# Index chunks handled in pairs, low parts of the down weights subtracted on VectorE, and a new order of every engine's work

## The edit

- Index chunks are cast, spilled, replicated and XORed two at a time (17 pairs, the last of one chunk). A features slot holds a pair's XOR for one mask; TensorE decodes chunk by chunk out of it.
- Buffers: 3 raw pairs where 2 raw chunks were, 2 pairs of codes where 4 chunks were, 3 replicated pairs where 4 chunks were, 7 features slots of double size where 8 were.
- For chunks 22 to 32 (down) there is no remainder matmul and no low cast: VectorE subtracts the high part from the PSUM bank and writes the low part.
- All orders are new. The first letters of the load queue (SP) were `abcAcacAAbcaCbbgghAACa` and are `acbagbgbbhhcaaAAAicilA` (a: x, b: attention weights, c, g, h, i: small constants, A: an index chunk, C: a replicate). TensorE's (PE) string has its decodes (letter D before, x after) at other places: 12 decodes stood ahead of the last step of the first projections (I), 8 do now; 100 stood ahead of the first gate product (~), 104 do now.
- The program is built with a dynamic DMA scratch size of 2048.

```diff
-RING = 8
-REPS = 4
-CODES = 4
+DMA_SCRATCH = 2048
+RAW = 3
+RING = 7
+REPS = 3
+CODES = 2
+DIRECT_FROM = 22
...
 MERGE = {
     "SP": (
-        "abcAcacAAbcaCbbgghAACahAniClACinnhCAjmnklAAjmACjlCACjmACAklCCmAooCkAAoCkCCAAoAApACACCACpACACCACCAACCACACCACACC"
-        "Cff"
+        "acbagbgbbhhcaaAAAicilAcAAjmCljACAjjCAlhAnAAlnAAmmCkknmnACACAokkCAAoAAACCoApAoAAACACAACApACCCACCff"
     ),
     "Pool": (
-        "qqqNOqMNMONMONMO22228@@@@8@@@@::ddddddddddd"
+        "qqqNqMONMONOMNOM22228@@@@8@@@@::ddddddddddd"
     ),
     "Activation": (
-        "BCvsuBCvsuBvsvCwBCEBLKJCBuGsCBJLKEEuzJKLBCRGBCGTJKzRBTECBCLEGXRGBCTEXCBzGRXETGzEXBECCBB4BC4CG4G4EGBCEGEB?CCEGB"
-        "(_CEG_B(*_BG*_({{{{*|(ECC-*B-G--BECEGGBEB?CCGECG___(_E{{{*({|GE*BGEG<EC>G<>E~dBC~~BddEG~~Gd~dBCEEGG~CdBBEE~CCB"
-        "dGd~GdCEGE~~dGEdEGG"
+        "svuvwvsvuLKJsBCsuLJKBCuBCzJRKELTEBGzCJzLKGRTEXBGRETzCEBGXRGETCXBGCEXBE44BG4CGCE4GEBGCEBCGE?GEEBG__(_G_*C({{{{("
+        "*|*E-(-*G-BE-CGEGEBG?EGE(G__E_(_{{{{**|GEGEE<<>>EC~BE~CBddC~d~~dBEEd~Ed~~EdCd~d~~EdEdE"
     ),
     "DVE": (
-        "qrqHvurqvDrDDvDuvwDDDDqNMrDuDDDDyDDPMNzDDu}MSPNDDDMNSVDPDDDDVDDYSPDzVYDDDSDzDDYVDDzDY012DD0D1D23D053DD1201532D"
-        "D35D5DD7D8DDDD9DD##@$[[%#]&]^$[D^D$%]#%&[^$D]D{D^&%D{}DD&DD,D,-D,-D-,555-D5DD7D8DDDD9DD##@@@@@$[%[][^]]&[^$]^D"
-        "{{{^%DDD&{DDDDDD,D.D/,:.D;D/D:DD;DD>DD>dddDDDdddDDDDDDDdDDDDDDDdDDDDDDdDDdDDDDDDdDff"
+        "qrvuqvrwvvqruNqMHyruMPNDDDDuMNDSPDzDDDMDNSVPDDVYSPDzVYDSzzDDYV}YDDDD012D0312D30512D0351253DD5D7D8DD9DD#@#[$][$"
+        "]^%[%^]&#[^&#]$^D{%{DD&D$D%,&,-}-5,D5-,5-D5D78DDD9D##$@@@@@%$[[]%&]D[[]^^]D^D{{{&^{DDDD,,..//::GGGGGGGGGGGGGGG"
+        "GGGGGGGGD;D;G>>ddDDdDDDGDDGdGdDGdDDDGdGDddddDDGDDGGff"
     ),
     "PE": (
-        "tItIDDDItDIFDDDDIIIIDDDDtIIIIQFFIIIIQUDDDDDDDDWUFFQDDDDDDDWUFQWDDDDFUDDWDDDZZZZFFDDDDDDDF6DDFDDDD!FDDDDDDDF)FD"
-        "D`)DD`D``)|++)+F+DDDDDDFD6FDDDDDF!DDDDFD``DD`)D`|)F+DDDDDF+DDDDFDDD=FDDDD=DDDFdd~~~d~d~~~FddeeDDDDDDDDeFFd~eeD"
-        "DDDDDDDF~d~d~FDDDDDDDDdeFdeFDDDDDDDDFeeFee"
+        "tIItIIIIItItIIIIQxxxxxxxxIFIIIQFUxxxxxxxUWFQxxxxxWUFQFxxxxxxWUxxFWxxxxZZZZFFxxxxxxFxxxx6FxxxxFxx!xFxxxxxxFxxxx"
+        "F``)xx``)|+)++x)xF+xxxFxxxxF6xxxxxFx!xxFxxxxFxxx``F)`xx`)|++xxxxFxxxxxxxxx==xxxx~~ddd~d~de~~xxxxxxxxxxxxxxxx~e"
+        "ddee~edee~ddd~~xxxxxxxxxxxxeeee"
     ),
 }
...
+def chunks_of(j):
+    return range(2 * j, min(2 * j + 2, CHUNKS))
+
+
+def pair_columns(j):
+    return sum(chunk_columns(k) for k in chunks_of(j))
+
+
+def taken(g):
+    j, m = divmod(g, GROUPS)
+    return GROUPS * chunks_of(j)[-1] + m + 1
+
+
+def direct(k):
+    return k >= DIRECT_FROM
+
+
+def lows(k):
+    return sum(direct(i) == direct(k) for i in range(k + 1))
...
             def load_idx(k):
-                if k >= 2:
-                    sp.wait_ge(compact_ready, k - 1)
-                dst = idx_raw[:, k % 2, 0:chunk_columns(k)]
+                j, i = divmod(k, 2)
+                columns = chunk_columns(k)
+                if j >= RAW:
+                    sp.wait_ge(compact_ready, j - RAW + 1)
+                dst = idx_raw[:, j % RAW, columns * i:columns * i + columns]
                 if k < GU_CHUNKS:
                     u, w = k // 2, k % 2
                     sp.dma_start(dst.rearrange("p (k n) -> p k n", k=KD),
-                                 (gidx, uidx)[w].rearrange("(k p) n -> p k n", p=P)[:, :, P * u:P * u + WIDTH[u]]).then_inc(idx_in[k % 2], 16)
+                                 (gidx, uidx)[w].rearrange("(k p) n -> p k n", p=P)[:, :, P * u:P * u + WIDTH[u]]).then_inc(idx_in[j % RAW], 16)
                 else:
                     o = k - GU_CHUNKS
-                    sp.dma_start(dst, didx[P * o:P * o + P, :]).then_inc(idx_in[k % 2], 16)
-
-
-            def replicate(k):
-                sp.wait_ge(spilled[k % CODES], 16 * (k // CODES + 1))
-                if k >= REPS:
-                    sp.wait_ge(features_ready, GROUPS * (k - REPS + 1))
-                columns = QUARTERS * chunk_columns(k)
-                sp.dma_start(idx_rep[:, k % REPS, 0:columns // 2].bitcast(U8),
-                             idx_scr[k, :, 0:columns].unsqueeze(1).broadcast_to([R, QUARTERS, columns])).then_inc(rep_in[k % REPS], 16)
+                    sp.dma_start(dst, didx[P * o:P * o + P, :]).then_inc(idx_in[j % RAW], 16)
+
+
+            def replicate(j):
+                sp.wait_ge(spilled[j % CODES], 16 * (j // CODES + 1))
+                if j >= REPS:
+                    sp.wait_ge(features_ready, GROUPS * (j - REPS + 1))
+                columns = QUARTERS * pair_columns(j)
+                sp.dma_start(idx_rep[:, j % REPS, 0:columns // 2].bitcast(U8),
+                             idx_scr[j, :, 0:columns].unsqueeze(1).broadcast_to([R, QUARTERS, columns])).then_inc(rep_in[j % REPS], 16)
...
                 elif kind == "compact":
 
-                    act.wait_ge(idx_in[b % 2], 16 * (b // 2 + 1))
+                    loads = sum(len(chunks_of(j)) for j in range(b % RAW, b + 1, RAW))
+                    act.wait_ge(idx_in[b % RAW], 16 * loads)
                     if b >= CODES:
                         act.wait_ge(spilled[b % CODES], 16 * (b // CODES))
-                    columns = chunk_columns(b)
-                    nc.scalar.activation(idx_code[:, b % CODES, 0:columns], idx_raw[:, b % 2, 0:columns], ACT.Copy,
+                    columns = pair_columns(b)
+                    nc.scalar.activation(idx_code[:, b % CODES, 0:columns], idx_raw[:, b % RAW, 0:columns], ACT.Copy,
                                          scale=float(1 << CODE_SHIFT)).then_inc(compact_ready, 1)
                 elif kind == "spill":
                     act.wait_ge(compact_ready, b + 1)
-                    columns = chunk_columns(b)
+                    columns = pair_columns(b)
                     act.dma_start(idx_scr[b, :, 0:QUARTERS * columns].rearrange("r (q n) -> r q n", q=QUARTERS),
                                   idx_code[:, b % CODES, 0:columns]).then_inc(spilled[b % CODES], 16)
-                elif kind in ("high", "low"):
+                elif kind in ("high", "low") and not (kind == "low" and direct(b)):
 
                     part = ("high", "low").index(kind)
                     dst, rows, _ = weight_target(b, part)
                     if part == 0:
                         act.wait_ge(features_used, GROUPS * (b + 1))
                     else:
-                        act.wait_ge(remainder_ready, b + 1)
+                        act.wait_ge(remainder_ready, lows(b))
                     src = cb[0:rows, b % 2, 0:chunk_columns(b)]
                     if b < GU_CHUNKS:
                         src = src.rearrange("p (k n) -> p k n", k=KD)
-                    nc.scalar.activation(dst, src, ACT.Copy).then_inc((weight_hi, weight_lo)[part], 1)
+                    nc.scalar.activation(dst, src, ACT.Copy).then_inc((weight_hi, weight_lo[0])[part], 1)
...
-                        dve.wait_ge(features_used, g - RING + 1)
-                    words = QUARTERS * chunk_columns(b) // 2
+                        dve.wait_ge(features_used, taken(g - RING))
+                    words = QUARTERS * pair_columns(b) // 2
                     V.tensor_scalar(features[:, g % RING, 0:words], idx_rep[:, b % REPS, 0:words], flip_sb[:, m:m + 1], None,
                                     ALU.bitwise_xor).then_inc(features_ready, 1)
...
+                elif kind == "low" and direct(b):
+                    dst, rows, _ = weight_target(b, 1)
+                    src = cb[0:rows, b % 2, 0:chunk_columns(b)]
+                    if b < GU_CHUNKS:
+                        src = src.rearrange("p (k n) -> p k n", k=KD)
+                    dve.wait_ge(weight_hi, b + 1)
+                    V.tensor_tensor(dst, src, weight_target(b, 0)[0], ALU.subtract).then_inc(weight_lo[1], 1)
...
             def decode(k, m):
-                columns, slot = chunk_columns(k), features[:, (GROUPS * k + m) % RING, :].bitcast(F8)
+                j, i = divmod(k, 2)
+                columns, pair, slot = chunk_columns(k), pair_columns(j), features[:, (GROUPS * j + m) % RING, :].bitcast(F8)
                 for part in range(2):
                     for q in range(QUARTERS):
                         last = T.matmul(cb[R * q:R * q + R, k % 2, 0:columns], table[:, part, m, :],
-                                        slot[:, columns * q:columns * q + columns],
+                                        slot[:, pair * q + columns * i:pair * q + columns * i + columns],
                                         start=m == 0 and part == 0, stop=m == GROUPS - 1 and part == 1)
                 return last
 
@@ -960,19 +994,21 @@
                     last = T.transpose(dst[:, P * k:P * k + P], cols[:, k:k + 1].broadcast_to([P, P]), id32[:])
                 return last
 
+            def wait_low(k):
+                pe.wait_ge(weight_lo[direct(k)], lows(k))
+
             def step(kind, b, m):
                 n = TILES * b + m + 1
-                if kind == "features":
-
```

(41 more changed lines are left out.)

## The program it belongs to

```python
x = x + attention(layernorm(x))           # Wq, Wk, Wv, Wo of 512 columns
x = x + quantised_expert(layernorm(x), fside, ctx)
h = layernorm(x)
gate = einsum("bsh,oh->bso", h, lut[gate_idx])    # 1376 x 512 indices, int32
up   = einsum("bsh,oh->bso", h, lut[up_idx])      # 1376 x 512
h    = silu(gate) * up
x = x + einsum("bsh,oh->bso", h, lut[down_idx])   # 512 x 1376
```

## The kernel as it stood

| what | value |
|---|---|
| time, median of 3 runs | 220.03 us (217.93 to 223.21) |
| profiled execution: its own time | 220.19 us |
| profiled execution: span of core 3 | 218.3 us (cores 209.3 to 218.3); the page below is core 2, 217.4 us |
| PE busy | 187.0 us, 86% |
| DVE busy | 146.8 us, 68% |
| ACT busy | 111.8 us, 51% |
| POOL busy | 61.2 us, 28% |

### One profiled run, no edit

The page is one execution under the profiler, slowest core; times in us unless marked ns, Lnnn a source line. Parts: engine busy times, 40 slices in busy tenths (PEclk is TensorE's granted clock), DMA queues, the critical chain, the costliest instruction groups (busy, mean ns, idle before and its releaser), DMA issues.

```text
span 217.4 us, 5498 instructions; the slowest of 8 cores (209.3 to 218.3 us)
## 1 busy us (share of the span) xinstructions
PE 187.0 (86%) x2223; PEld 99.8 (46%) x2225; DVE 146.8 (68%) x333; ACT 111.8 (51%) x203; POOL 61.2 (28%) x55
## 2 busy tenths in 40 slices
PE   0068799999969899986958988799999999999993
PEld 0023334444544654432423634353788646585541
DVE  2256795999985863999999999999323425070512
ACT  2452884384726564165469956877153324422440
POOL 5002049799993000130350003203021201021110
PEclk9999999999988999999999999999999999999999
DMA  6699588939370867855275856224035033022002
GB/s 166 163 235 269 167 240 221 265 85 301 96 238 16 205 113 259 185 173 144 59 214 147 205 155 182 66 79 157 3 93 115 13 98 109 27 96 63 0 0 96
DMA packets 33442, 29.99 MB, mean 138 GB/s; under 512 B 8391, under 2 KB 24392, under 8 KB 33418
## 3 DMA queue, kind: packets, MB, share of 16 engines
q1 hardware_dynamic: 28666, 27.52, 46.1%
q10 hardware_dynamic: 4752, 2.13, 3.5%
HBM read 26.46 MB, written 3.18 MB: 136 GB/s over the span
## 4 chain that ended last, share of the span: by engine, by line
PE 52%; DVE 24%; DMA 12%; issue 5%; SPq 3%; ACT 2%; POOL 0%; DVEq 0%; ACTq 0%
PE fb L944 18%; PE cb L952 16%; PE qb L944 6%; DVE features L716 6%; DMA region<-wqkv 4%; DMA home<-wo 3%; DMA idx_raw<-gidx 3%; DVE small L870 3%; PE cb L979 2%; PE fb L1022 2%; PE qb L1033 2%; PE qb L1044 2%; DVE small L809 2%; DMA idx_scr<-idx_code 1%; DVE home L823 1%
## 5 line engine op out<-in xcount | busy, mean ns | idle before, releaser
L952 PE MATMUL cb<-features,table 128*32 128x512 fp8e5 (+1 forms) x1056 | 63.7, 380 | 3.0 <-ACT up_l L568 2.4
L716 DVE TENSOR_SCALAR features<-idx_rep,flip_sb 128x1024 uint16<-128x1024 uint16 (+1 forms) x132 | 58.9, 489 | 3.4 <-PE cb L952 2.9
L952 PEld LDWEIGHTS cb<-features,table 128*32 128x32 f16 x1056 | 25.3, 97 | 35.0 <-issue 9.8
L568 ACT ACTIVATE down<-cb 128x512 f16<-128x512 f32 (+1 forms) x22 | 12.6, 592 | 27.0 <-PE cb L952 14.0
L924 DVE TENSOR_TENSOR sil<-sil,fb 128x256 f32<-128x256 f32 (+1 forms) x11 | 4.6, 419 | 31.5 <-PE fb L944 18.1
L944 PE MATMUL fb<-wqkv_h,xnT 128*128 128x512 f16 x64 | 22.1, 410 | 3.8 <-DVE wqkv_l L728 2.0
L550 ACT ACTIVATE idx_code<-idx_raw 128x512 uint8<-128x512 int32 (+1 forms) x33 | 20.3, 618 | 8.3 <-DMA idx_raw<-gidx 6.2
L519 POOL TENSOR_TENSOR home<-sil,home 128x256 f16<-128x256 f32 (+1 forms) x11 | 7.8, 708 | 49.7 <-ACT home L538 49.7
L492 POOL TENSOR_TENSOR rn<-rn,mhalf 128x24 f32<-128x24 f32 x4 | 17.3, 4329 | 1.3 <-DVE rn L755 1.3
L464 POOL TENSOR_TENSOR rstdq<-rstdq,mhalf 128x1 f32<-128x1 f32 x6 | 4.6, 761 | 39.8 <-DVE rstdq L679 39.8
L944 PE MATMUL qb<-down,home 128*128 128x512 f16 (+1 forms) x66 | 15.4, 379 | 0.0
(11 more groups left out here) (146 smaller groups left out, 330.7 us busy)
## 6 DMA issues: line engine op xcount, KB each, us to landing
idx_rep<-idx_scr SPq DMA_DIRECT2D x31, 256.0 KB, 3.6
idx_raw<-didx SPq DMA_DIRECT2D x11, 256.0 KB, 3.0
idx_raw<-gidx SPq DMA_DIRECT2D x10, 256.0 KB, 4.1
idx_raw<-uidx SPq DMA_DIRECT2D x10, 256.0 KB, 3.8
region<-wqkv SPq DMA_DIRECT2D x4, 512.0 KB, 7.4
idx_scr<-idx_code ACTq DMA_DIRECT2D x31, 64.0 KB, 2.7
xa<-xperm SPq DMA_DIRECT2D x4, 256.0 KB, 4.7
home<-sideT SPq DMA_DIRECT2D x4, 256.0 KB, 4.4
```

Source lines behind the costliest of these rows:

```text
L568: nc.scalar.activation(dst, src, ACT.Copy).then_inc((weight_hi, weight_lo)[part], 1)
L716: V.tensor_scalar(features[:, g % RING, 0:words], idx_rep[:, b % REPS, 0:words], flip_sb[:, m:m + 1], None, ALU.bitwise_xor).then_inc(feat ...
L952: last = T.matmul(cb[R * q:R * q + R, k % 2, 0:columns], table[:, part, m, :], slot[:, columns * q:columns * q + columns], start=m == 0 an ...
```

## Forecast, written ahead of the run

TensorE's 187 us of work was taken as the bound from below. The terms 8 - 2 + 3 + 4 = 13 us off 220 gave 207 us, plus 1 for TensorE's idle time: 208 us, range 201 to 215.

## Measured

Run time went down by 1.6%.

The kernel after takes 216.78 us (median of 20 runs, 214.31 to 219.10) beside 220.68 us before (20 runs). The ratio is 0.984, 95% interval 0.981 to 0.988: 1.6% faster, where 5.5% was forecast. In some executions the cores of one die show a lower granted clock and the time is some per cent longer; the ratios compare executions without that. The profiled execution took 216.87 us, its cores spanned 209.4 to 215.1 us.

The account below looks back on a forecast made before the run.

Parts of the forecast that it names:

- 1 us added on top: Whole kernel: TensorE's work less 3 us would leave 23 us idle instead of 31, so 207 us became 208.
- 8 us from an earlier start: Start: input and weight loads ahead of every index chunk land by about 16 us; first projection ends some 8 us earlier.
- 2 us given back in the attention: Attention: about 12 decodes of 0.45 us move behind the projections, and about 2 us are given back.
- 3 us from the middle: Middle: paired XORs save VectorE 5 us, TensorE gets about 11 more decodes, so 3 us are counted.
- 4 us from the tail: Tail: fewer decodes, 1.8 us, and fewer remainder matmuls, 2.5 us; the sum counts 4 us.
- 11 more decodes there: Middle: TensorE gets about 11 more decodes, so the XOR saving of 5 us is counted as 3.
- VectorE's saving of 5 us: Middle: one XOR of 2048 words takes about 790 ns against 986 for two; 29 such pairs give 5 us.
- four decodes fewer: Tail: 28 decodes stand behind the first gate product where 32 stood, 1.8 us.
- nine remainder matmuls fewer: Tail: about nine remainder matmuls of 0.22 to 0.32 us go from TensorE, 2.5 us.
- The rival of the prediction: Attention: engines starve for late pairs, decodes pile up in the tail, about 222 us; no own chance, slower by over 2% 0.05.

## Afterwards

### Why the prediction missed: the early start was real, its decodes had to be paid for

The forecast was 208 us (201 to 215) with four steps and 1 us added on top: 8 us from an earlier start, 2 us given back in the attention, 3 us from the middle, 4 us from the tail. Measured: 216.78 us against 220.68, ratio 0.984 (0.981 to 0.988).

The main cause: an earlier start gained 9.2 us, and the attention gave back 7.0 of them, above all because decodes that had run in TensorE's idle start now run where TensorE has next to no room: eight more decodes there are 3.6 us of matmuls by themselves. The middle, which also has eight decodes more, grew by 1.6 us where it was to shrink by 3.

**The start, forecast -8 us: right.** With input and weight loads ahead of all index loads, the first projection ends at 20.7 us instead of 29.9 (medians of the cores), 9.2 us earlier.

**The attention, forecast to give back 2 us: the step that failed.** It gave back 7.0 us (36.0 to 43.0 us from the first feature projection to the output projection). The prediction saw that about 12 decodes of 0.45 us lose their place in the idle start and move behind the projections, 5.4 us of matmuls, and put them at 2 us without a reason, as if the engine had room there. It had not. Of the kernel before, core 0, TensorE was busy 14.0 of the first 30.2 us and 16.9 of the next 16.9; after the change, 9.7 of 19.5 and 13.5 of 16.9. The 10.7 us that these two stretches became shorter are 3.0 us of idle time and 7.7 us of work moved on. In the attention it was already busy 32.6 of 36.6 us and is now 37.8 of 43.2. It decodes 32 times between these two points instead of 24: 3.6 us of matmuls. Three runs bear on it. Eight decodes' worth of matmuls added to the attention of the kernel before took it from 36.0 to 40.1 us. Halving the decodes there in the kernel after (7.1 us of matmuls left out) shortened the attention by 5.1 us, part of it shorter stops, and the kernel to 0.969 of what it was. Taking 4 to 5 us off VectorE in the same place changed nothing clear of noise (ratio to the kernel before 0.981 against 0.984). So the main cause is work displaced from an idle stretch into one that TensorE fills.

Decoding one chunk at a time, in buffers of the same bytes, left the attention at 43.6 us, so it is not the size of the pairs either.

The 7.0 us divide in the traces like this (medians of the cores). TensorE is 4.8 us more busy (32.6 to 37.4), of which eight decodes are 3.6 us and the rest is matmuls at a lower clock. The granted clock was 0.96 or lower in the attention on 6 of 8 cores after and on 2 of 8 before: for a part of it the clock stood at the lower of its two levels, 1.2 instead of 2.4 GHz. The two cores after that kept 1.00 were busy 36.0 and 36.4 us, eight decodes above the 32.6 before, and needed 41.3 and 41.5 us for the attention; the others needed 41.7 to 45.1. TensorE's idle time grew by 2.3 us (3.2 to 5.5), of which 1.1 are stops of its issue while code was fetched (3.9 after, 2.8 before; below), the rest waits for other engines. Whether clock, stops and waits would have come without the eight decodes is open.

The price of a decode is also not one number for every order: 16 decodes' worth of matmuls added to the kernel before cost only 1.0% (2.3 us of 7.1), and the eight of them in the middle stretch cost some 1 us there.

**The middle, forecast -3 us: wrong in sign.** It grew from 70.4 to 72.0 us. The prediction counted 11 more decodes there against VectorE's saving of 5 us; it is 8 more decodes (72 instead of 64). TensorE's busy time on core 0 rose from 62.0 to 66.6 us, VectorE's hardly fell (65.6 to 65.3). The pairs saved VectorE 5.0 us there (70.2 us busy with one chunk at a time), but it now does the work of 70 single XORs in this stretch where it was 63, as 35 wide ones, and makes two subtractions, which the forecast did not count. That the 5 us of the forecast came out is in part luck: it priced a pair at 196 ns saved, the difference of the durations (986 less 790 ns), but VectorE's durations overlap, and a wide XOR saved 130 ns (below), 35 times and not 29. And of the 5.0 us only 1.8 showed: one chunk at a time took the middle to 73.8 us, remainder matmuls instead of the subtraction to 74.5, both to 75.6 (cores 0 to 3). Both parts help, and the new order costs more than they bring. Which of its placements does that was not tried.

**The tail, forecast -4 us: right in sum, by terms that err in opposite ways.** It went from 60.6 to 56.5 us. The forecast gave four decodes fewer 1.8 us and nine remainder matmuls fewer 2.5 us. With the remainder matmuls and their casts put back alone the tail took 59.8 us: they were worth 3.3 us, and what is left for the decodes is 0.8 us. The forecast also put all their worth in the tail; putting them back cost 3.3% (1.016 against 0.984), 7.1 us, of which the trace shows 3.3 us in the tail and 2.5 in the middle.

In ratios to the kernel before: the new order alone 1.023, with pairs 1.016, with pairs and subtraction 0.984; with the subtraction and one chunk at a time, one execution of 220.43 us, about 1.00. So the change is faster because of the subtraction first (2 to 3%) and the pairs second (0.7% without the subtraction, within the noise, and some 1.5% with it, by one execution); the order, the part for which most was forecast, loses by itself. The rival of the prediction (VectorE and TensorE starve for pairs that come late) named the right stretch for the loss and the wrong mechanism: VectorE waited for replicates at most 2.0 us on a core in the whole kernel. The DMA scratch size of 2048 was in all runs built on the kernel after and was not tried by itself.

### What to carry to other kernels

When a stage is pulled forward, split the time saved into idle time and work of the fullest engine, by its busy time in that stretch before. Only the idle part is a gain; the work goes somewhere, and its price is read from the stretch that receives it. And an instruction pair that costs little on a full engine (11 remainder matmuls with their casts) can be worth more than its own durations when the buffer it holds is on the way of the next step: here the next decode waited 1.3 us for the cast and 0.2 us for the subtraction in its place. A saving by fewer, wider instructions is priced by the time from one start to the next, as durations can overlap.

### What the runs showed of the hardware

**TensorE stopped at the ends of its code blocks.** The score step is 64 matmuls of 32x32 by 64 columns. On all 8 cores of the kernel after it was cut after the 36th matmul, with 2.6 to 4.0 us in which TensorE had nothing that the profile shows to wait for. TensorE's timeline, core 0 (start us, length us, what, idle before and what ended it):

```profile
60.50 1.09 PE L1080 MATMUL qb<-region 32*32 32x64 f32 x64
61.42 0.72 PE L1069 MATMUL qb<-region 32*32 32x64 f32 x36
64.78 0.64 PE L1069 MATMUL qb<-region 32*32 32x64 f32 x28 [2.63 <-issue]
```

In the kernel before four cores stop after the 43rd matmul of such a step (1.8 to 2.6 us). The place is one in the stream of instructions and not in the work. Counted in matmuls from the start, every such stop of over 0.3 us, in all kernels of this case, stands after 466, 592 or 593, 718 to 720, 846 or 973 matmuls (one more after 339): 126 or 127 apart, which with as many weight loads and a few waits is some 256 instructions. Two runs moved other work to these places. With half of the attention's decodes left out, 128 matmuls fewer, the stop after 593 is gone, and the next place, where four cores of the kernel after stop for 0.3 to 0.5 us, stops seven cores for 0.5 to 2.5 us; with 64 matmuls added to the attention of the kernel before and 64 more behind it, all 8 cores stop after 973 (0.4 to 3.5 us), where none did.

What TensorE waits for is its code. The profile has a queue of kind "instruction" beside those of the data; on the page of the kernel after:

```profile
q8 instruction: 17, 0.28, 0.5%
```

These are 17 packets of 16,384 bytes. In the stop shown one of them starts at 62.33 us and takes 0.97 us, and TensorE goes on 1.5 us after its end. So it is with all 118 stops of the eight traces: TensorE goes on 1.1 to 1.6 us after the end of such a packet. DMA was busy to 0.89 meanwhile on core 4. Columns: stretch, its length, busy us (and instructions) of PE, PEld, DVE, ACT, POOL, granted clock, DMA share, GB/s:

```profile
67.70:70.50 2.80, 0.02 (x2) 0.00 (x0) 1.13 (x2) 0.84 (x1) 0.00 (x0) 1.00 0.89 252
```

The Trainium skill, page "Runtime: NRT & Kernel Launch", section "Instruction fetch mechanics", says that each sequencer fetches its code ahead over a DMA queue of its own, in blocks of 16 KiB or 256 instructions, and that this is mostly hidden, as instructions are issued more slowly than the fetch delivers them. The trace agrees with the blocks and the queue; that the fetch is hidden does not hold where small matmuls follow each other densely, by 2.6 to 4.0 us here. No run thinned the data loads, so what share they have in the length of a stop is open.

**A wider XOR saves the fixed part.** In the kernel before, the XOR of 1024 words took 493 ns. The kernel after, VectorE's groups by form:

```profile
L742 DVE TENSOR_SCALAR features<-idx_rep,flip_sb 128x2048 uint16<-128x2048 uint16 x60 | 45.5, 790 | 2.0 <-DMA idx_rep<-idx_scr 2.0
```

790 ns for 2048 words are 196 ns less than two of 493, but that is not what a pair saves, as an XOR starts some 80 ns before the one ahead of it ends. The same 4096 words in four XORs of the kernel before and in two of the kernel after, core 0 (start us, length us, what):

```profile
103.77 1.67 DVE L716 TENSOR_SCALAR features<-idx_rep,flip_sb 128x1024 uint16<-128x1024 uint16 x4
99.95 1.41 DVE L742 TENSOR_SCALAR features<-idx_rep,flip_sb 128x2048 uint16<-128x2048 uint16 x2
```

From one start to the next it is 396 ns for 1024 words and 662 ns for 2048 (medians of back-to-back XORs), so a pair saves 130 ns. Over the kernel it is 7.7 us for 64 XORs fewer, 120 ns each. The Trainium skill, page "Perfetto Trace Analysis", section "Optimizing Scalar/DVE Operations", gives VectorE about 60 ns of fixed access cost on SBUF for an operation, with twice that in the profiled duration, and advises larger operations where the engine is saturated. The trace agrees in kind, as a part of each duration lies under the next instruction; the saving per instruction taken away is 120 to 130 ns here, about twice the page's 60. The gain on the kernel was small: with remainder matmuls in both, pairs took the ratio from 1.023 to 1.016, and their intervals overlap.

**The clock fell in the middle of the run.** The kernel after on core 4, the same columns:

```profile
56.00:59.00 3.00, 0.64 (x40) 0.65 (x44) 3.00 (x4) 1.33 (x2) 2.29 (x2) 0.97 0.72 169
59.00:62.00 3.00, 3.00 (x102) 2.56 (x93) 2.88 (x5) 0.34 (x1) 3.00 (x1) 0.50 0.48 140
62.00:65.00 3.00, 3.00 (x31) 1.52 (x33) 1.26 (x3) 2.77 (x5) 1.36 (x1) 0.96 0.57 98
```

The granted clock is 0.50, the 1.2 GHz level, in the second row. Just before, TensorE had waited 2.9 us for ScalarE, which waited for VectorE:

```profile
58.36 1.55 PE L1069 MATMUL qb<-region 32*32 32x64 f32 x64 [2.91 <-ACT region L639]
59.67 1.95 PE L1080 MATMUL qb<-region 32*32 32x64 f32 x64
```

The 64 matmuls across the fall took 1.55 us and the next 64 took 1.95 us, where 64 of the same took 1.09 us at full clock above.
